# Handing scores to the maxima head by head, and turning the maxima in another bank, in an attention and feed-forward kernel on eight cores

## The chip, the cores and the metric

The kernel runs on all 8 cores of one Trainium2 chip; each core computes one of the 8 batch elements with the same program and shares nothing with the others. The metric is the device time of the slowest core in microseconds (us). Each core has TensorE (matrix products, PE in the rows), VectorE (DVE), ScalarE (ACT), GpSimd (POOL) and SyncE (SP), each with its own queue of instructions; they wait for one another by semaphores. TensorE writes its results into PSUM, which is used here as 8 banks of 128 partitions by 512 numbers.

## The reference

```python
# x: (8, 256, 256); 16 heads of 16; latent 64
q = x @ Wq;  c = x @ Wkv_down;  k = c @ Wk_up;  v = c @ Wv_up      # split into heads
q, k = rotary(q), rotary(k)                                        # on the last 12 of each head's 16
scores = einsum('bhqd,bhkd->bhqk', q, k) * 0.25                    # causal mask: -inf above the diagonal
out = einsum('bhqk,bhkd->bhqd', softmax(scores), v)
x = layernorm(x + out)
Wg, Wu, Wd = (w_int - 128) * scale                                 # int32 weights
h = silu(x @ Wg.T) * (x @ Wu.T);  y = h @ Wd.T                     # 256 -> 1024 -> 256
return layernorm(x + y)
```

## The kernel before, in words

A core holds 256 tokens in two tiles of 128. After the projections, q and k are rotated on VectorE and GpSimd, turned on TensorE and copied by ScalarE to `stack_t`, where each head has 32 of the 128 rows. The 16 heads go in 8 units of two heads: unit u has heads 2u and 2u + 1. Even units use the rows 0 to 63 of TensorE, odd units the rows 64 to 127, one head on 32 rows.

The softmax needs the maximum of every query's scores before the exponential. So scores are computed twice. `scores(u)` (L593) computes them with queries on the partitions into the banks `front[u % 2]`, one bank for a head. `maxima(u)` (L379) on VectorE adds the mask, negates and takes the minimum: four instructions a unit, each followed by a read of the accumulator, which puts the negated maximum into a spare column of `stack[0]`. For every group of four heads (two units) `turn_less(g)` (L619) turns this stack once more, with the negated maxima in it, into `ps_less`; ScalarE copies it to `less_t` (`move_less`, L270; the last group's copy is on VectorE, L425). `scores_t(u)` (L631) then computes the scores with keys on the partitions and the maximum already taken off, into `back[u % 2]`; `exponential(u)` (L266) follows on ScalarE, a causal mask on GpSimd (L233), and `weigh(g)` (L650) multiplies with v. `turn_output(g)` turns the result back after a copy by VectorE (`move_output`, groups 0 to 2) or ScalarE (group 3, L313).

Each engine works off its program in the written order. TensorE's is the list of calls from L673 to L725. `ps_less` lies in `back[0]`, in the columns behind those of the scores, so `turn_less` waits there for exponentials. `project_v` stands between `turn_less(0)` and `scores(3)` as one piece (L691), and the copy of v (L296) on ScalarE ahead of the first exponentials.

The `look` instructions (SEEN, L56) go over the integer weights once and count values too large for the short form of the product. Each is 512 or 1024 columns wide, on ScalarE (L281) or VectorE (L419). They need only the weights and must all be done before `ps_over` (L718), which stands behind `turn_output(3)` on TensorE and ahead of matmuls that only keep TensorE busy (L720) during the first norm. The feed-forward part follows from L728.

Of the kernel before, what the change touches and what calls it, by code (L numbers as in the profile page):

```python
# [8 lines left out]
ACT = mybir.ActivationFunctionType  # L9
# [9 lines left out]
P = 128  # L19
# [31 lines left out]
READS = 2 * UH  # L51
TCOL = S + P
# [3 lines left out]
SEEN = ((0, 0, 1024), (0, 1024, 1024), (1, 0, 512), (1, 512, 512), (1, 1024, 512), (1, 1536, 512),  # L56
# [5 lines left out]
def build(nc, x_tok, x_t, wq, wkv_down, wkv_up, rope_t, gate_w, up_w, down_w, gate_s, up_s, down_s, out):  # L62
    with ExitStack() as ctx:
# [70 lines left out]
        ps_less = back[0][:, :, TCOL:]  # L134
# [117 lines left out]
        def _(act):  # L252
# [23 lines left out]
            def look(first, end):  # L276

                for n in range(first, end):
                    w, at, size = SEEN[n]
                    act.wait_ge(ld_w[w], 16)  # L280
                    act.activation(low[w][:, at:at + size], raw[:, w, at:at + size].bitcast(U32), ACT.Relu,  # L281
                                   bias=largest[:], accum_out=over[:, n:n + 1]).then_inc(seen, 1)
# [10 lines left out]
            look(0, 1)  # L293
# [3 lines left out]
            look(2, 3)  # L297
            exponential(0)
            look(3, 4)
# [7 lines left out]
            look(1, 2)  # L307
            exponential(6)
            exponential(7)
            look(4, 6)  # L310

# [40 lines left out]
        def _(dve):  # L352
# [26 lines left out]
            def maxima(u):  # L379

                dve.wait_ge(s_done, u + 1)
# [47 lines left out]

            look(6)  # L430
            look(7)
            move_output(0)
# [99 lines left out]
        def _(pe):  # L532
# [31 lines left out]

            def turn_q(half):
# [27 lines left out]
            def scores(u):  # L593

                g = u // UH
                if u == 0:
                    pe.wait_ge(turned[1], 2)
                elif u == 1:
# [3 lines left out]
                if u == 0:  # L602
                    pe.wait_ge(q_moved[0], 1)
                    pe.wait_ge(k_moved[0], 1)
                elif u == UH:
# [4 lines left out]
                heads = range(UH * u, UH * (u + 1))  # L610
                for h in heads:
                    q, k, ps = stack_t[0][rows_of(h), g, :], stack_t[1][rows_of(h), g, :], front[u % 2][:, h % UH, :]
                    pe.matmul(ps[:, 0:P], q[:, 0:P], k[:, 0:P], start=True, stop=False, skip_group_check=True)  # L613
                for h in heads:
                    q, k, ps = stack_t[0][rows_of(h), g, :], stack_t[1][rows_of(h), g, :], front[u % 2][:, h % UH, :]
                    op = pe.matmul(ps[:, P:TCOL], q[:, P:S], k, start=False, stop=True, skip_group_check=True)  # L616
                op.then_inc(s_done, 1)
# [13 lines left out]
            def scores_t(u):  # L631
# [5 lines left out]
                elif u == 1:  # L637
                    pe.wait_ge(k_moved[1], 1)
                    pe.wait_ge(v_ready, 1)
# [10 lines left out]
            def weigh(g):  # L650
# [5 lines left out]

                pe.wait_ge(reduced, READS * (UNITS - 1 if g < 2 else UNITS))
                for t in range(TT):
# [24 lines left out]
            scores(0)  # L683
            scores(1)
# [12 lines left out]
            turn_less(1)  # L697
            scores(5)
            scores_t(2)
            scores(6)  # L700
            scores_t(3)
            turn_less(2)
            scores(7)
# [110 lines left out]
```

## Time and profile before

| | |
|---|---|
| median of 3 runs | 54.66 us (52.99 to 54.9) |
| the profiled execution | 53.4 us |
| span of its slowest core (core 4) | 51.5 us |
| spans of all cores | 50.1 to 51.5 us |
| busy: TensorE, VectorE, ScalarE, GpSimd | 43.2, 33.7, 29.2, 15.2 us |
| mean granted TensorE clock | 0.977 to 0.998 of full speed |
| VectorE's waits for scores ahead of maxima | 3.6 us in 4 waits |
| stretch of the scores (about 12 to 30 us): first maxima, last exponential's start | 12.81, 27.1 us |

The profile is one execution on the slowest core. Times count from the span's start. The records of matmuls overlap, since matmuls are pipelined, and their ends are modelled; an fp32 matmul has two records, for its two passes. In the rows L numbers are lines of the kernel before. A tile's name stands without its number: "first" is `front` and "back" is either of the `back` banks. In the timelines rows that follow one another with the same form are merged, with their count behind an x.

### The profile page before, as it was taken

How to read it: one execution, taken by the hardware profiler on the slowest of the kernel's cores; microseconds unless marked ns; L12 is line 12 of the kernel's file. 1: busy time of each engine (PE TensorE's matmuls, PEld its weight loads, DVE VectorE, ACT ScalarE, POOL GpSimd, SP SyncE). 2: the span in 40 equal slices, each digit the busy share in tenths (PEclk: the TensorE clock that was granted, in tenths of full speed). 3: DMA queues.
4: the chain of work that ended last, by engine and by line, in shares of the span. 5: the costliest groups of instructions: out<-in, count | busy, mean ns of one | idle time of the engine just before them, and what ended most of it. 6: DMA issues, size and time to landing. Idle time of an engine off the chain costs nothing.

```text
span 51.5 us, 1092 instructions; the slowest of 8 cores (50.1 to 51.5 us)
## 1 busy us (share of the span) xinstructions
PE 43.2 (84%) x382; PEld 31.6 (61%) x382; DVE 33.7 (65%) x142; ACT 29.2 (57%) x60; POOL 15.2 (29%) x30
## 2 busy tenths in 40 slices
PE   2997999988889969898999989989999999991000
PEld 1331769855657949596555434348999999990000
DVE  1880003950996597966899989681588885559930
ACT  0180020052596997589979795973678866950400
POOL 5400000799929359956708100000000000000000
PEclk9999999999999999999999999999999999999999
DMA  0389339999999960000000000000000000000033
GB/s 0 72 248 204 108 35 248 337 369 391 297 260 322 329 185 0 0 0 0 0 13 0 0 0 0 0 0 0 0 0 6 13 0 0 0 13 0 0 102 102
DMA packets 3766, 4.71 MB, mean 91 GB/s; under 512 B 752, under 2 KB 3184, under 8 KB 3760
## 3 DMA queue, kind: packets, MB, share of 16 engines
q1 hardware_dynamic: 3200, 4.23, 27.3%
q10 hardware_dynamic: 560, 0.39, 3.0%
q8 instruction: 4, 0.07, 0.5%
q14 instruction: 2, 0.02, 0.1%
HBM read 4.36 MB, written 0.26 MB: 90 GB/s over the span
## 4 chain that ended last, share of the span: by engine, by line
PE 65%; DVE 15%; DMA 8%; ACT 4%; issue 2%
PE back L740 16%; DVE negated L386 9%; DMA wd_sb<-wkv_down 8%; PE first L751 7%; PE first L661 6%; PE first L536 6%; PE back L545 4%; PE first L553 3%; PE first L616 3%; PE first L613 3%; PE back L627 3%; PE first L669 2%; PE back L643 2%; PE back L691 2%; DVE z L516 2%
## 5 line engine op out<-in xcount | busy, mean ns | idle before, releaser
L386 DVE CUSTOM_DVE_ANT_0 negated<-first,mask_sb 128x128 f32<-128x128 f32 (+1 forms) x32 | 9.3, 353 | 3.6 <-PE first L616 3.6
L268 ACT ACTIVATE pex<-back 128x768 f32<-128x768 f32 x8 | 6.3, 807 | 1.0 <-PE back L646 1.0
L740 PE MATMUL back<-x1t_high,w_high 128*128 128x256 f32 x32 | 6.5, 285 | 0.1
L740 PE MATMUL back<-x1t_low,w_high 128*128 128x256 f32 x32 | 6.5, 286 | 0.0
L218 POOL TENSOR_SCALAR w_high<-raw 128x1024 fp32r<-128x1024 int32 x6 | 6.2, 1049 | 1.0 <-DMA raw<-up_w 1.0
L237 POOL TENSOR_SCALAR_AFFINE_SELECT pex<-pex 128x512 f32<-128x512 f32 x8 | 5.1, 638 | 4.3 <-ACT pex L268 4.0
L487 DVE SCALAR_TENSOR_TENSOR hf<-back,us_sb,sg 128x256 f32<-128x256 f32 x8 | 3.9, 484 | 3.0 <-ACT sg L336 2.2
L336 ACT ACTIVATE sg<-back,gs_sb 128x256 f32<-128x256 f32 x8 | 3.8, 475 | 3.1 <-PE back L740 3.1
L740 PEld LDWEIGHTS back<-x1t_high,w_high 128*128 128x128 f32 x32 | 5.0, 192 | 0.6 <-DVE x1t_high L460 0.6
L281 ACT ACTIVATE w_low<-raw,largest 128x512 fp32r<-128x512 uint32 (+1 forms) x6 | 5.1, 860 | 0.0
L536 PE MATMUL back<-warm 128*128 128x512 bf16 x10 | 4.3, 589 | 1.0 <-DVE warm L353 1.0
L740 PEld LDWEIGHTS back<-x1t_low,w_high 128*128 128x128 f32 x32 | 5.0, 191 | 0.1
L225 POOL TENSOR_TENSOR stack<-stack,swp 128x96 f32<-128x96 f32 x8 | 2.8, 393 | 7.2 <-DVE swp L369 7.2
L643 PE MATMUL back<-less_t,stack_t 32*128 32x256 f32 x32 | 4.9, 424 | 0.0
L616 PE MATMUL first<-stack_t 32*128 32x256 f32 x32 | 4.3, 376 | 0.0
L367 DVE TENSOR_TENSOR stack<-first,rope_sb 128x256 f32<-128x256 f32 x3 | 1.3, 421 | 4.6 <-PE first L553 4.6
L263 ACT ACTIVATE stack_t<-back 128x512 f32<-128x512 f32 x2 | 1.2, 598 | 4.9 <-PE back L573 4.9
L613 PE MATMUL first<-stack_t 32*128 32x128 f32 x32 | 3.3, 307 | 0.7 <-ACT stack_t L287 0.4
L751 PE MATMUL first<-w_high,hid_high 128*128 128x256 f32 x16 | 3.7, 283 | 0.0
L751 PE MATMUL first<-w_high,hid_low 128*128 128x256 f32 x16 | 3.7, 283 | 0.0
L478 DVE TENSOR_TENSOR hid_low<-hf,hid_high 128x256 fp32r<-128x256 f32 x8 | 3.3, 416 | 0.2 <-ACT hid_high L329 0.2
L329 ACT ACTIVATE hid_high<-hf 128x256 fp32r<-128x256 f32 x8 | 3.3, 409 | 0.3 <-DVE hf L487 0.3
(92 smaller groups left out, 86.4 us busy)
## 6 DMA issues: line engine op xcount, KB each, us to landing
raw<-gate_w SPq DMA_DIRECT2D x1, 1024.0 KB, 7.3
raw<-up_w SPq DMA_DIRECT2D x1, 1024.0 KB, 10.0
raw<-down_w SPq DMA_DIRECT2D x1, 1024.0 KB, 13.0
xt_sb<-x_t SPq DMA_DIRECT2D x1, 256.0 KB, 3.8
wq_sb<-wq ACTq DMA_DIRECT2D x2, 128.0 KB, 4.1
res<-x_tok SPq DMA_DIRECT2D x1, 256.0 KB, 13.2
out<-z SPq DMA_DIRECT2D x2, 128.0 KB, 1.7
wd_sb<-wkv_down ACTq DMA_DIRECT2D x1, 128.0 KB, 4.0
```

The costliest lines, as they stand in the source:

```text
L218: pool.tensor_scalar(high[w][:, cols], raw[:, w, cols], -ZERO_POINT, 1.0, ALU.add, ALU.mult)\
L237: pool.affine_select(out=blocks, in_=blocks, compare_op=ALU.is_ge, fill=0.0, base=0, pattern=[[0, UH * TT], [1, P]], channel_multiplier=-1 ...
L268: act.activation(pex[u][:, :, 0:TCOL], back[u % 2][:, :, 0:TCOL], ACT.Exp, scale=SCORE_SCALE).then_inc(exp_done, 1)
L281: act.activation(low[w][:, at:at + size], raw[:, w, at:at + size].bitcast(U32), ACT.Relu, bias=largest[:], accum_out=over[:, n:n + 1]).the ...
L386: dve.tensor_tensor_reduce(out=negated[:, u % 2, t, hh, 0:mask.shape[1]], in0=front[u % 2][:, hh, of], in1=mask, scale=-1.0, scalar=-MASKE ...
L487: dve.scalar_tensor_tensor(out=hf[f % 4][:], in0=ps_u[f % 2], scalar=us_sb[:, f:f + 1], in1=sg[f % 2][:], op0=ALU.mult, op1=ALU.mult).then ...
L536: pe.matmul(at, warm[:].to_broadcast([P, P]), warm[:].to_broadcast([P, 512]), start=True, stop=True)
L613: pe.matmul(ps[:, 0:P], q[:, 0:P], k[:, 0:P], start=True, stop=False, skip_group_check=True)
L616: op = pe.matmul(ps[:, P:TCOL], q[:, P:S], k, start=False, stop=True, skip_group_check=True)
L643: pe.matmul(ps[:, 0:S], k[:, 0:P], q, start=True, stop=False, skip_group_check=True)
L740: op = pe.matmul(ps[f % 2], w[wp][:, k, f * P:(f + 1) * P], x1t[xp][:, k, :], start=(m == 0), stop=(m == len(todo) - 1))
L751: op = pe.matmul(ps_y[t], hid[xp][:, f, t * P:(t + 1) * P], w_down[wp][:, f, :], start=(f == 0 and m == 0), stop=(f == KF - 1 and m == len ...
```

## The change

The scores and the maxima are handed over by single heads: `scores(u, n)` computes one head (both of its blocks one after the other) and raises the semaphore, `maxima(u)` waits for each head, and a head's bank is free as soon as this head's two maxima of the unit two earlier are done. In odd units the second head comes first. `ps_less` moves from `back[0]` to the bank of the first head (hh = 0) of the odd units, so `turn_less` waits for no exponential, and an odd unit's scores of that head wait until ScalarE has copied `less_t`. `project_v` is two calls: one ahead of the first scores, one behind `scores(3, 1)`. Of the looks, the first of 1024 columns becomes two of 512; ScalarE does these two ahead of the first exponential and the 1024 wide one and two of 512 behind the last; VectorE has six instead of four.

```diff
-SEEN = ((0, 0, 1024), (0, 1024, 1024), (1, 0, 512), (1, 512, 512), (1, 1024, 512), (1, 1536, 512),
+SEEN = ((0, 0, 512), (0, 512, 512), (0, 1024, 1024), (1, 0, 512), (1, 512, 512), (1, 1024, 512), (1, 1536, 512),
...
+def heads_in_turn(u):
+    return (0, 1) if u % 2 == 0 else (1, 0)
...
-        ps_less = back[0][:, :, TCOL:]
+        ps_less = front[1][:, 0, 0:S].rearrange("p (t n) -> p t n", t=TT)
...
-            look(2, 3)
+            look(1)
             exponential(0)
-            look(3, 4)
             move_less(1)
...
             exponential(5)
-            look(1, 2)
             exponential(6)
             exponential(7)
-            look(4, 6)
-
+            look(2)
+            look(3)
+            look(4)
             act.wait_ge(pv_done, GROUPS)
...
-                for t, of, mask in ((0, slice(0, P), mask_sb[:, P:]), (1, slice(P, TCOL), mask_sb[:])):
-                    for hh in range(UH):
+                for n, hh in enumerate(heads_in_turn(u)):
+                    dve.wait_ge(s_done, UH * u + n + 1)
+                    for t, of, mask in ((0, slice(0, P), mask_sb[:, P:]), (1, slice(P, TCOL), mask_sb[:])):
...
+            look(5)
             look(6)
+            move_output(0)
             look(7)
-            move_output(0)
             look(8)
             move_output(1)
             look(9)
-
             move_output(2)
+            look(10)
...
+            def project_v(t):
+
+                pe.wait_ge(turned[1], 4)
+                pe.matmul(ps_v[:, t, :], c_sb[:, t * P:(t + 1) * P], wkv_sb[:, E:], start=True, stop=True)\
+                  .then_inc(v_done, 1)
...
-            def scores(u):
+            def scores(u, n):
-
-                g = u // UH
+
+                g, hh = u // UH, heads_in_turn(u)[n]
...
-                    pe.wait_ge(reduced, READS * (u - 1))
...
+                    pe.wait_ge(reduced, READS * (u - 2) + 2 * (n + 1))
+                if u % 2 == 1 and u >= 3 and hh == 0:
+                    pe.wait_ge(less_ready, u // 2)
...
             def turn_less(g):
 
                 pe.wait_ge(reduced, READS * UH * (g + 1))
-                if g >= 1:
-                    pe.wait_ge(exp_done, UH * g - 1)
-                else:
-                    pe.wait_ge(q_moved[1], 1)
...
-            scores(2)
+            scores(2, 0)
+            scores(2, 1)
+            scores(3, 0)
             turn_less(0)
-            pe.wait_ge(turned[1], 4)
-            for t in range(TT):
-                pe.matmul(ps_v[:, t, :], c_sb[:, t * P:(t + 1) * P], wkv_sb[:, E:], start=True, stop=True)\
-                  .then_inc(v_done, 1)
-            scores(3)
+            scores(3, 1)
+            project_v(1)
             scores_t(0)
-            scores(4)
+            scores(4, 0)
+            scores(4, 1)
             scores_t(1)
+            scores(5, 0)
             turn_less(1)
-            scores(5)
+            scores(5, 1)
             scores_t(2)
...
```

On TensorE, from `turn_less(0)` to `scores_t(0)`, before (L627 is `turn_less`, L691 `project_v`, L613 and L616 the two blocks of scores, L643 and L646 those of the turned scores):

```order
L627 MATMUL back0<-ident,stack0 128x128 [waits q_moved1,reduced]
L627 MATMUL back0<-ident,stack0 128x128
L691 MATMUL back1<-wkv_sb,c_sb 128x256 [waits k_turned]
L691 MATMUL back1<-wkv_sb,c_sb 128x256
L613 MATMUL first4<-stack_t1,stack_t0 128x128 [waits reduced]
L613 MATMUL first4<-stack_t1,stack_t0 128x128
L616 MATMUL first4<-stack_t1,stack_t0 128x256 x2
L643 MATMUL back0<-less_t,stack_t1 128x256 [waits less_ready]
```

And the same place now (L630 is `turn_less`, L571 `project_v`, L622 and L623 the scores of one head, L648 the turned scores):

```order
L622 MATMUL first4<-stack_t1,stack_t0 128x128 [waits reduced]
L623 MATMUL first4<-stack_t1,stack_t0 128x256
L630 MATMUL first4<-ident,stack0 128x128 [waits reduced]
L630 MATMUL first4<-ident,stack0 128x128
L622 MATMUL first4<-stack_t1,stack_t0 128x128 [waits less_ready,reduced]
L623 MATMUL first4<-stack_t1,stack_t0 128x256
L571 MATMUL back1<-wkv_sb,c_sb 128x256 [waits k_turned]
L648 MATMUL back0<-less_t,stack_t1 128x256 [waits q_moved1,less_ready]
```

One head of unit 3 stands ahead of `turn_less(0)`; the other, behind it, now waits for `less_ready`, and v's second part has gone from ahead of it to behind it. The same order of one head, `turn_less`, other head comes back for units 5 and 7.

On ScalarE, from exponential 3 to the output copy of the last group, before (L281 is a look, L268 an exponential, L313 the output copy):

```order
L268 ACTIVATE pex3<-back1 128x2x384 [waits t_done]
L268 ACTIVATE pex4<-back0 128x2x384 [waits t_done]
L268 ACTIVATE pex5<-back1 128x2x384 [waits t_done]
L281 ACTIVATE w_low0,over<-raw,largest 128x1024 [waits ld_w0]
L268 ACTIVATE pex6<-back0 128x2x384 [waits t_done]
L268 ACTIVATE pex7<-back1 128x2x384 [waits t_done]
L281 ACTIVATE w_low1,over<-raw,largest 128x512 [waits ld_w1] x2
L313 ACTIVATE o_sb<-first4 128x256 [waits pv_done]
```

And now (L284 is a look, L272 an exponential, L315 the output copy):

```order
L272 ACTIVATE pex3<-back1 128x2x384 [waits t_done]
L272 ACTIVATE pex4<-back0 128x2x384 [waits t_done]
L272 ACTIVATE pex5<-back1 128x2x384 [waits t_done]
L272 ACTIVATE pex6<-back0 128x2x384 [waits t_done]
L272 ACTIVATE pex7<-back1 128x2x384 [waits t_done]
L284 ACTIVATE w_low0,over<-raw,largest 128x1024 [waits ld_w0]
L284 ACTIVATE w_low1,over<-raw,largest 128x512 [waits ld_w1] x2
L315 ACTIVATE o_sb<-first4 128x256 [waits pv_done]
```

The 1024 wide look has moved from ahead of exponential 6 to behind exponential 7, where three looks now stand ahead of the output copy instead of two.

## Rows read from the trace of the kernel before

**Rows 1.** The page's first line, core 4.

```profile
span 51.5 us, 1092 instructions; the slowest of 8 cores (50.1 to 51.5 us)
```

**Rows 2.** The chain of waits in order of time: start us, us, what.

```profile
23.32 0.82 ACT pex L268
24.14 0.14 issue
24.28 0.41 PE back L627 x2
```

**Rows 3.** VectorE's timeline: start us, us, line, operation, count, [idle before <-releaser].

```profile
13.93 0.28 DVE L386 CUSTOM_DVE_ANT_0 negated<-first,mask_sb 128x128 f32<-128x128 f32 x1
...
17.38 0.29 DVE L386 CUSTOM_DVE_ANT_0 negated<-first,mask_sb 128x128 f32<-128x128 f32 x1 [1.14 <-PE first L616]
...
18.50 0.28 DVE L386 CUSTOM_DVE_ANT_0 negated<-first,mask_sb 128x128 f32<-128x128 f32 x1
...
22.78 0.29 DVE L386 CUSTOM_DVE_ANT_0 negated<-first,mask_sb 128x128 f32<-128x128 f32 x1 [0.41 <-PE first L616]
...
23.90 0.08 DVE L386 DVE_READ_ACCUMULATOR2_ANT stack<- 128x1 f32 x1
...
25.07 0.68 DVE L419 TENSOR_SCALAR_CACHE_REDUCE w_low<-raw 128x512 fp32r<-128x512 uint32 x1
...
26.27 0.42 DVE L428 COPY o_sb<-first 128x256 f32<-128x256 f32 x1
...
28.67 0.26 DVE L395 RECIPROCAL rinv<-first 128x16 f32<-128x16 f32 x1
...
30.45 0.26 DVE L395 RECIPROCAL rinv<-first 128x16 f32<-128x16 f32 x1 [0.21 <-PE first L669]
```

**Rows 4.** Waits: engine, line, releaser: us in total, times, longest us.

```profile
DVE negated L386 <- PE first L616: 3.6, 4, 1.8
```

**Rows 5.** TensorE's timeline from turn_less(0) to the scores of unit 4.

```profile
15.17 0.44 PE L627 MATMUL back<-ident,stack 128*128 128x128 f32 x2 [0.19 <-DVE stack L386]
15.45 1.03 PE L691 MATMUL back<-wkv_sb,c_sb 128*128 128x256 f32 x4
16.41 0.38 PE L613 MATMUL first<-stack_t 32*128 32x128 f32 x2
16.43 0.48 PE L643 MATMUL back<-less_t,stack_t 32*128 32x256 f32 x2
...
16.95 0.38 PE L616 MATMUL first<-stack_t 32*128 32x256 f32 x2
...
17.19 0.28 PE L613 MATMUL first<-stack_t 32*128 32x128 f32 x2
...
17.63 0.38 PE L616 MATMUL first<-stack_t 32*128 32x256 f32 x2
```

**Rows 6.** ScalarE's timeline: copies, exponentials and looks.

```profile
14.46 1.15 ACT L281 ACTIVATE w_low<-raw,largest 128x1024 fp32r<-128x1024 uint32 x1
...
15.65 0.38 ACT L273 ACTIVATE less_t<-back 128x256 f32<-128x256 f32 x1
16.51 0.60 ACT L296 ACTIVATE v_aug<-back 128x512 f32<-128x512 f32 x1 [0.48 <-PE back L691]
...
21.91 0.39 ACT L273 ACTIVATE less_t<-back 128x256 f32<-128x256 f32 x1 [0.59 <-PE back L627]
22.19 0.80 ACT L268 ACTIVATE pex<-back 128x768 f32<-128x768 f32 x1
...
26.36 1.51 ACT L268 ACTIVATE pex<-back 128x768 f32<-128x768 f32 x2 [0.32 <-PE back L646]
27.76 0.72 ACT L281 ACTIVATE w_low<-raw,largest 128x512 fp32r<-128x512 uint32 x1
...
28.46 0.72 ACT L281 ACTIVATE w_low<-raw,largest 128x512 fp32r<-128x512 uint32 x1
...
29.54 0.38 ACT L313 ACTIVATE o_sb<-first 128x256 f32<-128x256 f32 x1 [0.27 <-PE first L661]
```

More of the change, by code:

```diff
@@ L274, in move_less, with look @@
                     .then_inc(less_ready, 1)
[L276 to L282, printed above, removed]
+            def look(n):
+                w, at, size = SEEN[n]
+                act.wait_ge(ld_w[w], 16)
+                act.activation(low[w][:, at:at + size], raw[:, w, at:at + size].bitcast(U32), ACT.Relu,
+                               bias=largest[:], accum_out=over[:, n:n + 1]).then_inc(seen, 1)
             move_q(0)
@@ L292, in _ @@
                 .then_inc(k_moved[1], 1)
-            look(0, 1)
+            look(0)
             move_less(0)
@@ L379, in maxima @@
             def maxima(u):
-                dve.wait_ge(s_done, u + 1)
                 if u == 0:
                     dve.wait_ge(consts, 2)
-                for t, of, mask in ((0, slice(0, P), mask_sb[:, P:]), (1, slice(P, TCOL), mask_sb[:])):
-                    for hh in range(UH):
+                for n, hh in enumerate(heads_in_turn(u)):
+                    dve.wait_ge(s_done, UH * u + n + 1)
+                    for t, of, mask in ((0, slice(0, P), mask_sb[:, P:]), (1, slice(P, TCOL), mask_sb[:])):
                         dve.tensor_tensor_reduce(out=negated[:, u % 2, t, hh, 0:mask.shape[1]],
@@ L591, in rows_of @@
                 return slice(h % GH * LANES, (h % GH + 1) * LANES)
-            def scores(u):
-                g = u // UH
+            def scores(u, n):
+                g, hh = u // UH, heads_in_turn(u)[n]
                 if u == 0:
                     pe.wait_ge(turned[1], 2)
+                    pe.wait_ge(q_moved[0], 1)
+                    pe.wait_ge(k_moved[0], 1)
                 elif u == 1:
@@ L600, in scores @@
                 else:
-                    pe.wait_ge(reduced, READS * (u - 1))
[L602 to L605, printed above, removed]
+                    pe.wait_ge(reduced, READS * (u - 2) + 2 * (n + 1))
+                if u % 2 == 1 and u >= 3 and hh == 0:
+                    pe.wait_ge(less_ready, u // 2)
+                if u == UH:
                     pe.wait_ge(k_moved[0], 2)
@@ L609, in scores @@
                     pe.wait_ge(k_moved[1], 1)
[L610 to L617, printed above, removed]
+                rows = rows_of(UH * u + hh)
+                q, k, ps = stack_t[0][rows, g, :], stack_t[1][rows, g, :], front[u % 2][:, hh, :]
+                pe.matmul(ps[:, 0:P], q[:, 0:P], k[:, 0:P], start=True, stop=False, skip_group_check=True)
+                pe.matmul(ps[:, P:TCOL], q[:, P:S], k, start=False, stop=True, skip_group_check=True)\
+                  .then_inc(s_done, 1)
             def turn_less(g):
                 pe.wait_ge(reduced, READS * UH * (g + 1))
-                if g >= 1:
-                    pe.wait_ge(exp_done, UH * g - 1)
-                else:
-                    pe.wait_ge(q_moved[1], 1)
                 for t in range(TT):
@@ L636, in scores_t @@
                     pe.wait_ge(exp_done, u - 1)
-                elif u == 1:
+                elif u == 0:
+                    pe.wait_ge(q_moved[1], 1)
+                else:
                     pe.wait_ge(k_moved[1], 1)
@@ L657, in weigh @@
                 pe.wait_ge(reduced, READS * (UNITS - 1 if g < 2 else UNITS))
+                if g == 2:
+                    pe.wait_ge(less_ready, GROUPS)
                 for t in range(TT):
@@ L682, in _ @@
             turn_k(0)
-            scores(0)
-            scores(1)
+            project_v(0)
+            scores(0, 0)
+            scores(0, 1)
+            scores(1, 0)
+            scores(1, 1)
             turn_q(1)
             turn_k(1)
-            scores(2)
+            scores(2, 0)
+            scores(2, 1)
+            scores(3, 0)
             turn_less(0)
-            pe.wait_ge(turned[1], 4)
-            for t in range(TT):
-                pe.matmul(ps_v[:, t, :], c_sb[:, t * P:(t + 1) * P], wkv_sb[:, E:], start=True, stop=True)\
-                  .then_inc(v_done, 1)
-            scores(3)
+            scores(3, 1)
+            project_v(1)
             scores_t(0)
-            scores(4)
+            scores(4, 0)
+            scores(4, 1)
             scores_t(1)
+            scores(5, 0)
             turn_less(1)
-            scores(5)
+            scores(5, 1)
             scores_t(2)
-            scores(6)
+            scores(6, 0)
+            scores(6, 1)
             scores_t(3)
+            scores(7, 0)
             turn_less(2)
-            scores(7)
+            scores(7, 1)
             scores_t(4)
```

## The prediction, made before the result was known

> **What bounds the kernel now.** I read the page first: the slowest core spans 51.5 us [rows 1], and its profiled execution took 53.4 us, so 1.9 us lie around the span. The sum below is made against 53.4 us. That is 1.26 us under the shown median of 54.66 us and within the runs' spread (52.99 to 54.9 us). Next the chain of waits: between 12 and 30 us it goes back and forth between VectorE's maxima, TensorE and the exponentials; the reader is to see that TensorE takes up turn_less(3) 0.14 us after an exponential ends [rows 2]. From here S(u) is a unit's scores, T(u) its turned scores, u0 to u7 the units.
>
> Then VectorE's timeline. A unit of maxima takes 1.12 us (17.38 to 18.50), half of one 0.56 us; u4 starts at 18.50, and u7, begun at 22.78, ends with its last accumulator at 23.90 + 0.08 = 23.98 us [rows 3]. Between units VectorE waited for scores 3.6 us in four waits, the longest 1.8 us before u0, so 1.8 us in the other three [rows 4]: this is what the change aims at. TensorE's timeline gives the prices and ScalarE's the position of the looks [rows 5, 6].
>
> **Prices from these rows.** A unit's scores sent to an idle TensorE start VectorE 0.97 us later (16.41 to 17.38) and are recorded for 0.92 us (16.41 to 16.95 + 0.38); a full-array instruction may start 0.07 us before the recorded end of what is ahead (15.45 + 1.03 against 16.41), so 0.85 us after such scores [rows 3, 5]. The two heads lie on different 32 rows and run side by side; one head alone has the same four passes on its own rows, so I give it the same 0.97 us. Behind T(0) on the same rows S(4) started 0.76 us later (16.43 to 17.19) and its record ended 0.82 us after that [rows 5]; 0.05 us more until VectorE has it. From the start of a turn_less to ScalarE's copy 0.48 us (15.17 to 15.65), the copy 0.38, and ScalarE to TensorE 0.14 us [rows 2, 5, 6]: 1.00 us. VectorE to TensorE: u1 ends at 13.93 + 1.12 + 0.08 = 15.13, turn_less(0) starts at 15.17: 0.04 us, which I round to 0.05 [rows 3, 5].
>
> **The change part by part.**
>
> *v in two parts.* project_v(0) falls between turn_k(0) and the first scores, where TensorE waits for ScalarE's copies of k. Half of the 0.96 us from project_v to the scores behind it (15.45 to 16.41 [rows 5]) fits that wait; I cost it at nothing. Were the cover gone, it would be 0.5 us.
>
> *Start of the stretch.* S(3, first head) may now start when u1's first head is reduced: 13.93 + 0.56 + 0.08 + 0.05 = 14.62. It runs ahead of turn_less(0), which needs the whole array and so moves from 15.17 to 14.62 + 0.85 = 15.47. The bank of turn_less is now the bank of S(3)'s second head, so that head waits for ScalarE's copy: 15.47 + 1.00 = 16.47. Everything behind it in TensorE's order waits too: project_v(1), T(0), S(4). Before, project_v ran during the copy [rows 5]. Now project_v(1) starts at 16.47 + 0.85 = 17.32; its two passes cost half of the 0.96 us between L691 and S(3), with rounding 0.53 us for the two and the change of tiling, so T(0) is at 17.85 (16.43 before), S(4) at 18.61, and VectorE sees S(4) at 18.61 + 0.82 + 0.05 = 19.48. Meanwhile VectorE ends u3 sooner: its second head arrives at 16.47 + 0.97 = 17.44 and is done at 18.00. But u4 starts at 19.48 instead of 18.50: **0.98 us late**.
>
> *v.* ScalarE's copy of v began 1.06 us after project_v's first pass (15.45 to 16.51) with four passes; with two, 0.63 us: 17.32 + 0.63 = 17.95. It takes 0.60, and 0.14 more to TensorE: T(1) at 18.69. S(5, first head) follows on the same rows at 19.45, recorded to 20.27; turn_less(1) at 20.20; ScalarE's copy at 20.68; S(5, second head) and T(2) at 21.20.
>
> *The steady period.* Before, turn_less, S(odd) and T stood in that order and S(odd) covered the copy. Now S(odd, second head) waits for the copy and holds T and S(even) behind it. Before, the two periods from u3 to u7 took 22.78 - 17.38 = 5.40 us, 2.70 each [rows 3]. Now, two units a period: exp(1) follows the copy (20.68 + 0.28, the step from one copy to the next exponential [rows 6]) at 20.96, ends 21.76, frees T(3) at 21.90; S(7, first) at 22.66, recorded to 23.48; turn_less(2) at 23.41, copy 23.89, S(7, second) at 24.41. The period is 24.41 - 21.20 = 3.21 us. The second head of u7 reaches VectorE at 25.38, is done at 26.02, and turn_less(3) starts at 26.07. It no longer waits for exp(4), which gave 24.28 before [rows 2]; that saves at most 0.3 us and is in this chain. So turn_less(3), weigh(0), T(6) and exp(6) come **1.79 us late**: exp(6) at 28.15 instead of 26.36 [rows 6].
>
> *The looks.* The 1024-column look stood between exp(5) and exp(6), where ScalarE waited for TensorE; there it cost nothing. Now it follows exp(7) with two of 512: 1.19 us (14.46 to 15.65) + 0.70 + 0.70 (27.76 to 28.46). Behind them in ScalarE's queue waits the copy of the last group's output, which turn_output(3), the second reciprocal and the norm wait for. From exp(6) to this copy it was 26.36 to 29.54 = 3.18 us, 0.27 of it a wait for weigh(3). Now it is two exponentials (27.76 - 26.36 = 1.40) + 2.59 = 3.99 us: **0.81 us more**. mask(7) and weigh(3) move with exp(7) and end before it.
>
> *Two more looks on VectorE.* Two looks cost 1.20 us (25.07 to 26.27). VectorE's line up to the first reciprocal gets 28.67 - 25.07 = 3.60 + 1.20 us, and it starts 1.79 us later with the copy of less: 28.67 + 1.79 + 1.20 = 31.66; pair 0 took from there to 30.45 less the 0.21 us waited [rows 3], 1.57 us, so it ends at about 33.2. The second reciprocal, at 30.45 before, comes at 30.45 + 2.60 = 33.05 by ScalarE's path. So at most 0.2 us; I take none, and leave it in the range.
>
> *Sum.* 1.79 + 0.81 = 2.60 us, and the rest follows unchanged: 53.4 + 2.6 = **56.0 us**, 4.9% more. Bounds: no loss from the start of the stretch (-0.98) and a period of 2.70 as now (-0.51) give 54.5; 0.1 us more in each of six handovers and VectorE's 0.2 give 56.8. Set on the median instead of the profiled execution it is 57.3 us.
>
> **A rule against the rows.** S(3)'s last passes started at 16.95 us, but T(0), behind them in the program and on other rows, started at 16.43 [rows 5]: matmuls on different rows overtake each other, and I let them. The Trainium skill, in "PSUM — Partial Sum Buffer", section "Engine vs sequencer instructions", says that "MATMULs start and complete in program order". By that rule the new order by head would be dear, as the next rival works out.
>
> **Rivals.**
> 1. *Matmuls start in program order.* A head's four passes now stand together; S(even, second head) and the T behind it would start only with the fourth pass of the head ahead, 16.95 - 16.41 = 0.54 us later each, so about 0.9 us for each of three periods: 56.0 + 2.7 = 58.7 us. The rows of 16.43 and 16.95 speak against it. Chance 0.04.
> 2. *The stretch keeps its length; only the looks cost.* If the second head's wait for the copy is made up by the earlier first heads, 53.4 + 0.81 = 54.2 us (+1.5%). For it: VectorE has a head in hand more often. Against: T and S(even) stand behind the wait. Chance 0.13.
> 3. *Not slower: the maxima run through.* If each head is there when VectorE comes to it, the 1.8 us of waits go [rows 4] and the looks take back 0.81: 52.4 us. The place is S(4): VectorE must have it by 18.00, the end of u3; it decides at T(0)'s start, which would have to be near 16.4 as before, hence S(3, second head) must not wait for a copy at 16.47. For it: turn_less needs no exponential any more. Against: the copy's 1.00 us is in the rows and nothing stands ahead of it to cover it. Chance 0.07, split evenly about -2%.
>
> **Numbers.** The forecast holds 0.76. Faster or slower by over 2% is about what a measurement can tell from no change, 1.07 us here. Faster: half of rival 3, 0.04. Within 2%: the other half, rival 2, 0.16. Slower: 0.80. The range 54.1 to 57.9 us takes in the bounds of the sum, most of the step to the median, and rival 2; it leaves out rivals 1 and 3 and the top of the step.
>
> **What would show it.** In the profile of the changed kernel: S(3, second head) about 1.0 us after turn_less(0) starts, with TensorE idle in between; VectorE idle for about 1.5 us before u4 and 0.9 to 1.0 us in the middle of u5 and of u7; u7 ending near 26.0 us on this core; about 3.2 us between turn_less(1) and turn_less(2); exp(6) near 28.1 us; and ScalarE's output copy starting right behind a look, without a wait. It is wrong if the idle time before u4 is under 0.3 us, if turn_less(3) starts before 24.5 us, or if the output copy still waits for weigh(3).

## The result, and the profile after

The changed kernel takes 64.4 us (median of 4 runs, 63.99 to 65.92) against 53.83 us before (52.94 to 54.9); the ratio is 1.211 (95% interval 1.199 to 1.223). Ratios here and below compare fast runs alone (here 63.99 and 64.27 us with 52.94 and 52.99 us), since most kernels also have runs in a slower state. Forecast were 56.0 us and a range up to 57.9 us: the direction came as forecast, the size did not. The loss is 10.6 us instead of 2.6.

The page of the changed kernel (core 1, profiled execution 65.92 us), where [rows 1] has the span of before: span, busy times, and in 40 slices TensorE's busy tenths and granted clock.

```profile
span 64.2 us, 1097 instructions; the slowest of 8 cores (60.1 to 64.2 us)
...
PE 54.3 (85%) x382; PEld 38.4 (60%) x382; DVE 35.2 (55%) x146; ACT 28.3 (44%) x58; POOL 15.2 (24%) x30
...
PE   3981999999969996999699999999799999998000
...
PEclk9999999999995555555555555999999999999998
```

The last line is the result. From the 13th to the 25th slice TensorE was granted half its clock, 1.2 instead of 2.4 GHz. Its busy line tells nothing of it: 85% of the span, as before (84%), since the same 382 matmuls take longer (54.3 us instead of 43.2). The other engines have little more to do: VectorE is busy for 35.2 us (33.7 before; the two looks more were priced at 1.2), ScalarE for 28.3 (29.2).

All eight cores show it. Mean granted clocks were 0.82 to 0.85 (0.977 to 0.998 before); it fell between 16.0 and 20.0 us and came back between 34.5 and 39.9 us. Core 1 began its scores about 2 us later than six of the others (turn_less(0) at 17.25 against 14.51 to 15.10 us), so I read core 4 (span 60.7 us) from here; its clock was at 0.5 from 18.35 to 35.42 us. Its stretches: length, busy us of TensorE, of its weight loads, of VectorE, ScalarE and GpSimd (count of each), then the granted clock, DMA share, GB/s.

```profile
12.00:16.00 4.00, 3.54 (x30) 2.46 (x22) 3.56 (x27) 2.17 (x5) 3.64 (x4) 1.00 1.04 303
16.00:20.00 4.00, 3.90 (x31) 3.16 (x32) 1.28 (x9) 2.00 (x4) 0.28 (x1) 0.79 0.29 90
20.00:24.00 4.00, 3.44 (x20) 2.35 (x18) 1.63 (x12) 1.08 (x2) 2.23 (x4) 0.50 0.00 0
24.00:28.00 4.00, 3.64 (x27) 2.50 (x22) 2.48 (x16) 1.13 (x3) 1.43 (x2) 0.50 0.00 0
```

TensorE's timeline on this core, to be held against [rows 5] (L630 is turn_less, L622 and L623 the scores of one head, L571 v's second part, L648 turned scores):

```profile
15.10 0.44 PE L630 MATMUL first<-ident,stack 128*128 128x128 f32 x2
16.10 0.46 PE L622 MATMUL first<-stack_t 32*128 32x128 f32 x2 [0.56 <-DVE stack L388]
16.40 0.59 PE L623 MATMUL first<-stack_t 32*128 32x256 f32 x2
16.92 0.70 PE L571 MATMUL back<-wkv_sb,c_sb 128*128 128x256 f32 x2
17.55 0.70 PE L648 MATMUL back<-less_t,stack_t 32*128 32x256 f32 x4
...
21.26 0.69 PE L630 MATMUL first<-ident,stack 128*128 128x128 f32 x2
22.51 0.55 PE L622 MATMUL first<-stack_t 32*128 32x128 f32 x1 [0.56 <-ACT less_t L277]
...
26.95 0.69 PE L630 MATMUL first<-ident,stack 128*128 128x128 f32 x2
28.20 0.55 PE L622 MATMUL first<-stack_t 32*128 32x128 f32 x1 [0.56 <-ACT less_t L277]
```

Until the clock fell, the forecast chain stands there step by step: unit 3's second head 1.00 us after turn_less(0) (1.00 forecast), v 0.82 us behind it (0.85), T(0) 0.63 us behind v (0.53). In the 3.3 us from 15.10 us to the fall at 18.35 us TensorE had two transpositions, one head on 32 of its 128 rows, half of v, and two heads of T(0) on 64 rows (unit 3's first head ran just before). Before, the 3.0 us from 15.17 us held the transpositions, all of v and four units' worth of scores on all rows: S(3), T(0) and S(4) in [rows 5], and T(1), which ended at 18.17 us there:

```profile
17.25 0.48 PE L643 MATMUL back<-less_t,stack_t 32*128 32x256 f32 x2
...
17.76 0.41 PE L646 MATMUL back<-less_t,stack_t 32*128 32x128 f32 x4
```

From turn_less(1) to turn_less(2) it then took 26.95 - 21.26 = 5.69 us instead of the forecast 3.21.

VectorE's waits before units 3 (second head), 4 and 5 (second head), from its timeline, against [rows 3, 4]:

```profile
17.03 0.29 DVE L388 CUSTOM_DVE_ANT_0 negated<-first,mask_sb 128x128 f32<-128x128 f32 x1 [0.61 <-PE first L623]
...
19.79 0.29 DVE L388 CUSTOM_DVE_ANT_0 negated<-first,mask_sb 128x128 f32<-128x128 f32 x1 [2.11 <-PE first L623]
...
24.17 0.29 DVE L388 CUSTOM_DVE_ANT_0 negated<-first,mask_sb 128x128 f32<-128x128 f32 x1 [2.16 <-PE first L623]
```

In all VectorE waits 10.2 us for scores on this core (3.6 before). The looks, last, on ScalarE, against [rows 6]:

```profile
34.76 1.51 ACT L272 ACTIVATE pex<-back 128x768 f32<-128x768 f32 x2 [2.80 <-PE back L651]
36.16 1.15 ACT L284 ACTIVATE w_low<-raw,largest 128x1024 fp32r<-128x1024 uint32 x1
...
38.70 0.37 ACT L315 ACTIVATE o_sb<-first 128x256 f32<-128x256 f32 x1
```

From exp(6) to the output copy 3.94 us (3.99 forecast, 3.18 before), and the copy starts without a wait, as forecast.

### The profile page after: what moved, and what is told of

Its sections match the earlier page's. It is cut to its first block, busy times and chain, and to the rows that moved or that the text cites. A ratio compares the mean times of both kernels' runs of the same rounds, so it can differ in the third digit from the quotient of the medians.

```text
span 64.2 us, 1097 instructions; the slowest of 8 cores (60.1 to 64.2 us)
## 1 busy us (share of the span) xinstructions
PE 54.3 (85%) x382; PEld 38.4 (60%) x382; DVE 35.2 (55%) x146; ACT 28.3 (44%) x58; POOL 15.2 (24%) x30
## 4 chain that ended last, share of the span: by engine, by line
PE 67%; DVE 17%; DMA 8%; ACT 2%; issue 2%
PE back L753 13%; DMA wd_sb<-wkv_down 8%; PE first L623 8%; PE first L622 6%; PE back L648 6%; PE first L764 6%; PE first L668 6%; DVE negated L388 5%; PE back L651 4%; PE back L548 3%; PE first L556 3%; PE first L630 3%; PE back L571 2%; DVE res L410 1%; PE back L539 1%
## 5 line engine op out<-in xcount | busy, mean ns | idle before, releaser
L623 PE MATMUL first<-stack_t 32*128 32x256 f32 x32 | 9.4, 502 | 0.0
L272 ACT ACTIVATE pex<-back 128x768 f32<-128x768 f32 x8 | 6.4, 809 | 5.9 <-PE back L651 5.9
L648 PE MATMUL back<-less_t,stack_t 32*128 32x256 f32 x32 | 8.5, 703 | 0.0
L622 PE MATMUL first<-stack_t 32*128 32x128 f32 x32 | 6.7, 383 | 1.7 <-ACT less_t L277 1.1
L622 PEld LDWEIGHTS first<-stack_t 32*128 32x128 f32 x32 | 5.1, 250 | 3.2 <-DVE stack L388 2.8
L651 PEld LDWEIGHTS back<-less_t,stack_t 32*128 32x128 f32 x32 | 5.3, 330 | 0.6
L623 PEld LDWEIGHTS first<-stack_t 32*128 32x128 f32 x32 | 5.2, 258 | 0.0
L651 PE MATMUL back<-less_t,stack_t 32*128 32x128 f32 x32 | 5.0, 416 | 0.0
L668 PE MATMUL first<-pex,v_aug 128*17 128x256 f32 (+1 forms) x64 | 4.8, 432 | 0.0
L648 PEld LDWEIGHTS back<-less_t,stack_t 32*128 32x128 f32 x32 | 4.1, 308 | 0.9 <-issue 0.9
```

The source lines that it names most:

```text
L272: act.activation(pex[u][:, :, 0:TCOL], back[u % 2][:, :, 0:TCOL], ACT.Exp, scale=SCORE_SCALE).then_inc(exp_done, 1)
L648: pe.matmul(ps[:, 0:S], k[:, 0:P], q, start=True, stop=False, skip_group_check=True)
L651: op = pe.matmul(ps[:, S:TCOL], k[:, P:S], q[:, P:S], start=False, stop=True, skip_group_check=True)
L668: op = pe.matmul(ps_o[g][hh * VP:hh * VP + VW, t * P:S], v_aug[:, t, g * GH + hh, :], w[:, 0:S] if t == 0 else w[:, S:TCOL], start=(t == 0 ...
```

## The experiments

Times are medians; "before" was run on the same chip in the same call. Clocks are means over a core's span. In these profiles about 0.97 to 1.0 is a core that kept its clock until 47 us or later (near the end it falls in nearly every one), 0.95 one that also lost it for 3.4 us, beginning between 24 and 27 us, and 0.82 to 0.93 one that lost it at about 16 to 20 us, for 6.8 us or more.

| kernel | us | before, us | granted clocks of the profiled execution |
|---|---|---|---|
| fill3 | 57.8 | 54.42 | 0.97 to 1.00 on all cores |
| fill_first | 57.31 | 53.19 | 0.985 to 0.998 on seven, 0.948 on one |
| fill_later | 60.89 | 53.19 | 0.90 to 0.93 on six, 0.99 on two |
| v_ahead | 55.6 | 53.19 | 0.97 to 1.00 on seven, 0.951 on one |
| bank_back | 62.27 | 54.42 | 0.83 on one, 0.95 on two, 0.97 to 1.00 on five |
| bank_only | 54.84 | 53.19 | 0.97 to 1.00 on seven, 0.956 on one |
| heads_only | 53.36 | 53.19 | 0.975 to 0.997 on all |
| v_behind | 54.18 | 53.19 | 0.97 to 1.00 on all |
| bank_v_behind | 61.44 | 53.2 | 0.83 to 0.88 on four, 0.99 on four |
| looks_only | 54.61 | 54.42 | 0.97 to 0.99 on all |
| v_ahead_looks | 56.88 | 53.2 | 0.975 to 0.99 on six, 0.953 and 0.955 on two |
| v_only | 53.69 | 54.42 | 0.98 to 1.00 on all |
| v_pockets | 52.52 | 53.19 | 0.97 to 1.00 on all |
| v_less3 | 52.61 | 53.19 | 0.97 to 0.99 on all |

### Is the clock the loss? Work in the waits: fill3

```diff
             turn_less(0)
+            fill(3, 3)      # 3 bf16 matmuls of 512 columns into back[0], free there
             scores(3, 1)
...                          # the same behind turn_less(1) and turn_less(2)
```

> The changed kernel with nothing moved, but three matmuls of 512 bf16 columns (0.22 us each at the full clock) behind turn_less(0), (1) and (2), in the place where TensorE waits for the copy of the turned maxima; they write into a bank that is free there. Theory A (the waits for that copy empty TensorE, the granted clock falls to 0.5 for 17 to 20 us, and this is what comes on top of the forecast 2.6 us): the clock stays at 1.0 up to the end of the feed-forward part on most cores, spans of 53.5 to 55 us, time 55.5 to 57 us. Rival B (the order by single heads alone lowers TensorE's work so far that the clock falls, whatever stands in the waits): the clock still falls, time 62 us or more.

The clock stayed up on all cores until 51 us, spans were 53.8 to 54.4 us on six and 56.3 us on two, the median 57.8 us, 0.8 us over what I expected. The two long cores began their scores 2.65 us late (turn_less(0) at 17.32 and 17.34 us, 14.67 us on core 0): that lies ahead of the changed stretch. Nine matmuls that compute nothing win back 6.6 us. So most of the loss is the clock. At the full clock the forecast chain could be read in whole: on core 0 VectorE waited 1.49, 0.97 and 0.92 us before u4 and in u5 and u7 (forecast about 1.5, and 0.9 to 1.0). Rival B fell.

### Which wait matters: fill_first and fill_later

```diff
             turn_less(0)
+            fill(3, 3)      # fill_first: here alone; fill_later: behind turn_less(1) and (2) alone
             scores(3, 1)
```

> The changed kernel with the three filling matmuls behind turn_less(0) alone, none behind turn_less(1) and (2). If the start of the stretch decides (rival C): as with all three, clock 1.0 on most cores, 56 to 58 us. If each wait counts by itself (theory A): the clock falls later, near unit 5, 61 us or more.

> The changed kernel with the three filling matmuls behind turn_less(1) and turn_less(2) and none behind turn_less(0). Theory C: the clock falls at 16 to 20 us as in the changed kernel, before the filled places are reached, 62 us or more. Rival A: half of the waits filled, the clock stays on most cores, under 60 us.

Filling the first wait alone kept the clock past 20 us on every core of the profiled execution (median 57.31 us); one core lost it for 3.4 us at 25.2 us. In the other three runs four, four and one core had a mean clock of about 0.95 too, so the open waits of units 5 and 7 can cost some clock by themselves, but later and for less time. On core 0, at the full clock, the three turn_less and VectorE's waits:

```profile
14.91 0.44 PE L630 MATMUL first<-ident,stack 128*128 128x128 f32 x2
...
19.77 0.44 PE L630 MATMUL first<-ident,stack 128*128 128x128 f32 x2
...
23.17 0.44 PE L630 MATMUL first<-ident,stack 128*128 128x128 f32 x2
```

```profile
19.02 0.29 DVE L388 CUSTOM_DVE_ANT_0 negated<-first,mask_sb 128x128 f32<-128x128 f32 x1 [1.49 <-PE first L623]
...
21.69 0.29 DVE L388 CUSTOM_DVE_ANT_0 negated<-first,mask_sb 128x128 f32<-128x128 f32 x1 [0.92 <-PE first L623]
...
25.10 0.29 DVE L388 CUSTOM_DVE_ANT_0 negated<-first,mask_sb 128x128 f32<-128x128 f32 x1 [0.87 <-PE first L623]
```

With the later waits filled instead, the clock fell between 16.3 and 18.7 us on six of eight cores. But it came back at 24.3 to 26.6 us, some ten microseconds sooner than in the changed kernel. The median, 60.89 us, lies between the two theories' times. Core 4 in stretches (columns as above):

```profile
16.00:20.00 4.00, 4.00 (x31) 3.23 (x30) 1.23 (x9) 2.00 (x4) 2.79 (x4) 0.68 0.79 250
20.00:24.00 4.00, 3.78 (x18) 2.09 (x19) 1.26 (x10) 1.08 (x2) 2.09 (x3) 0.50 0.00 0
24.00:28.00 4.00, 4.00 (x48) 3.08 (x47) 2.73 (x19) 2.12 (x4) 1.57 (x3) 0.97 0.00 0
```

So the start of the stretch decides whether the clock falls at 16 to 20 us (theory C), and what stands in the waits of units 5 and 7 decides how long it stays down. Neither theory had the second half.

### The cause inside the start: v_ahead

```diff
             turn_less(0)
+            project_v(1)
             scores(3, 1)
-            project_v(1)
             scores_t(0)
```

> The changed kernel with one line moved: v's second part goes ahead of the second head of unit 3, into the wait for the copy, where the whole of it stood before the change. Bank, single heads, waits of units 5 and 7 and looks stay. Theory C (the clock falls at the start of the stretch, where the wait for the copy and v behind it leave TensorE little to do): the clock stays at 1.0 on most cores, and unit 4 reaches VectorE about 1.0 us earlier than in the changed kernel at the full clock: spans near 53 us, time 54.5 to 56 us. Rival A (the waits of units 5 and 7 pull the clock down as well): a stretch at 0.5 that begins behind 20 us, 60 us or more.

One line moved takes the changed kernel from 64.4 to 55.6 us (ratio to before 1.029, 1.025 to 1.032). On core 0, TensorE from turn_less(0) on:

```profile
14.72 0.44 PE L630 MATMUL first<-ident,stack 128*128 128x128 f32 x2
14.99 0.60 PE L571 MATMUL back<-wkv_sb,c_sb 128*128 128x256 f32 x2
15.72 0.34 PE L622 MATMUL first<-stack_t 32*128 32x128 f32 x1
15.85 0.49 PE L648 MATMUL back<-less_t,stack_t 32*128 32x256 f32 x2
15.91 0.27 PE L622 MATMUL first<-stack_t 32*128 32x128 f32 x1
...
18.13 0.44 PE L630 MATMUL first<-ident,stack 128*128 128x128 f32 x2
19.13 0.46 PE L622 MATMUL first<-stack_t 32*128 32x128 f32 x2 [0.56 <-ACT less_t L277]
```

VectorE starts u4 there without a recorded wait:

```profile
17.43 0.29 DVE L388 CUSTOM_DVE_ANT_0 negated<-first,mask_sb 128x128 f32<-128x128 f32 x1
```

The wait of 1.00 us behind turn_less(0) is still there, but v lies in it, and unit 3's second head and T(0) run side by side again. Behind turn_less(1) the wait stands open, and seven cores keep their clock (spans 51.7 to 52.6 us). The eighth (55.9 us) began its scores 2.24 us late and lost the clock for 3.4 us at 26.6 us. At the full clock this move alone is worth about 1.5 us of span (fill_first 53.3 to 54.1 us on the six cores that neither began late nor lost the clock), more than the 1.0 expected.

### One part at a time: bank_back, bank_only, heads_only, v_behind, bank_v_behind

```diff
-        ps_less = front[1][:, 0, 0:S].rearrange("p (t n) -> p t n", t=TT)
+        ps_less = back[0][:, :, TCOL:]          # bank_back: in the changed kernel
...
-                if u % 2 == 1 and u >= 3 and hh == 0:
-                    pe.wait_ge(less_ready, u // 2)
...                                              # turn_less waits for exponentials, as before
```

> The changed kernel with the turned maxima back in back[0], as before the change: turn_less waits for exponentials again, the second head of an odd unit no longer for the copy. Heads handed over singly, v in two parts and the looks stay as changed. Theory A: no wait inside an odd unit, the clock stays at 1.0, and the time is that of before, plus 0.8 us of looks, less what is left of the 1.8 us of VectorE's waits: 53 to 55 us. Rival B (by head alone): the clock falls here too, 58 us or more.

With the wait for the copy gone and v still behind unit 3's second head, the profiled execution has one core that lost its clock at 16.1 us and seven that kept it past 20 us (two of these lost it for 3.4 us at about 25 us):

```profile
core 1: 60.7 us, clock 0.829
core 2: 53.0 us, clock 0.972
```

In four of five runs one to three cores were so, and not always the same ones: 61.89 to 63.01 us, 56.48 us in the fifth. My expectation that no wait means no fall was wrong. On the same chip the kernel before had one run of seven (56.08 us) with two cores at 0.84, so a part of this may be the chip's; those cores' spans were 54.1 and 54.4 us, though, and 60.0 to 61.3 us here.

At the full clock, on core 2, turn_less(0) and the start of u4:

```profile
14.73 0.44 PE L632 MATMUL back<-ident,stack 128*128 128x128 f32 x2
```

```profile
18.19 0.29 DVE L388 CUSTOM_DVE_ANT_0 negated<-first,mask_sb 128x128 f32<-128x128 f32 x1 [1.49 <-PE first L621]
```

VectorE waits the same 1.49 us here, but it has u3 done sooner: from turn_less(0) to u4 it takes 3.46 us, 4.11 us in fill_first (14.91 to 19.02) and 2.71 us in v_ahead (14.72 to 17.43). So u4 comes 0.65 us sooner when the wait for the copy goes, and 1.40 us sooner when v goes into that wait: v's place is the larger cause of the late u4.

```diff
+                if u % 2 == 1 and u >= 3:
+                    pe.wait_ge(less_ready, u // 2)      # bank_only: the kernel before, ps_less in front[1]
```

> The kernel before with the turned maxima alone moved to the bank of the odd units: the scores of units 3, 5 and 7 (both heads) wait for the copy; for unit 3 project_v covers the wait, for 5 and 7 nothing does. At the full clock units 5 and 7 start 0.66 us later each (a turn_less to its scores 1.00 us instead of 0.34), less 0.3 us at turn_less(3): about 1.0 us more. Theory A: these two waits pull the clock down on some cores: 58 us or more. Rival C (what pulls it down is the start of the stretch, around 15 to 19 us, where only half of TensorE's rows have work): the clock stays at 1.0, 54.3 to 55.5 us.

54.84 us; the clock was up past 20 us on all cores (rival C). Core 5 lost it for 3.4 us at 24.4 us, and two of the other three runs had two cores each at 0.95 to 0.96, so theory A has a small part too. The wait is there as priced: on core 0 turn_less(1) at 18.34, its unit's scores at 19.34 us.

```diff
-            scores(4)
+            scores(4, 0)
+            scores(4, 1)      # heads_only: every unit so, VectorE waits for each head
```

> The kernel before with the hand-over by single heads alone: one head's scores after the other, VectorE waits for each head, a head's bank is free by itself; order of the steps, bank of the turned maxima, v and looks as before. Theory A (the clock fell because TensorE waits for the copy inside odd units, and at v behind them): clock 1.0 on all cores, time that of before within 0.4 us. Rival B (by head alone is enough for the clock to fall): a stretch at 0.5 on one core or more, 58 us or more.

Ratio 1.004 (1.000 to 1.008): the hand-over by single heads, in the order of before, neither gains nor loses. VectorE's three waits were 1.13, 0.27 and 0.41 us on core 0, those of before.

```diff
             turn_less(0)
+            scores(3)
             pe.wait_ge(turned[1], 4)
             ...               # project_v, both parts
-            scores(3)         # v_behind
```

> The kernel before with project_v, whole, moved behind the scores of unit 3; nothing waits for a copy there that did not before. At the full clock the turned scores of unit 0 and the scores of unit 4 come 0.3 to 0.9 us later: 53.5 to 54.5 us. If v behind the scores is enough for the clock to fall: a stretch at 0.5 on some cores, 58 us or more; if the wait for the copy is needed as well: clock 1.0 throughout.

Ratio 1.020 (1.016 to 1.023), the clock up on all cores until 49 us: v behind the scores costs its time, and alone does not pull the clock down.

> The kernel before, units whole and looks as before, with the two edits that meet at the start of the stretch: the turned maxima in the odd units' bank (the scores of units 3, 5 and 7 wait for the copy) and project_v, whole, behind the scores of unit 3 instead of in the wait. Each of the two alone left the clock at 1.0 until 20 us on all cores. Theory C (the two together empty TensorE at 15 to 20 us): the clock falls to 0.5 there on most cores, 58 us or more. Rival D (the hand-over by single heads, with unit 3's first head ahead of turn_less(0), is needed as well): clock 1.0, and the time the sum of the two alone, 55 to 57 us.

This is bank_only and v_behind together. Four cores of the profiled execution lost the clock between 15.8 and 17.2 us, four did not; the first four cores:

```profile
core 0: 60.2 us, clock 0.830
core 1: 53.7 us, clock 0.996
core 2: 56.5 us, clock 0.882
core 3: 53.1 us, clock 0.996
```

In all four runs some cores fell, two to six by their mean clocks under 0.9, and which ones changed from run to run: 61.44 us. So single heads are not needed. In the changed kernel more cores fell, at least six in each of the four runs and all eight in one of them; whether the single heads do that is not shown, since v in two parts, the looks and the chip differ as well. With units whole, the open wait and v behind it bring the clock down together, and neither does it alone; with single heads v behind the head was enough on one to three cores (bank_back).

### The looks: looks_only and v_ahead_looks

```diff
             exponential(5)
-            look(1, 2)
             exponential(6)
             exponential(7)
-            look(4, 6)
+            look(2)
+            look(3)
+            look(4)      # looks_only: with SEEN and VectorE's looks as changed
```

> The kernel before with the looks of the change alone. The forecast's term: ScalarE's output copy comes 0.8 us later behind three looks, 0.8 us more (+1.5%), clock as before. Rival: the looks are hidden beside weigh and the masks, under 0.3 us.

> The changed kernel with v's second part ahead of unit 3's second head and the looks as before the change (10 looks, the 1024 wide one between exponentials 5 and 6). The looks were forecast at 0.81 us, and alone on the kernel before they cost about 0.6 us: against v ahead with the changed looks 0.5 to 0.8 us less, about 1.5% over the kernel before, clock 1.0 at the start. Rival: the maxima come later in this order, exponential 6 as well, and the 1024 wide look is not hidden: under 0.3 us less.

Alone the looks bring the two lowest runs to 53.66 and 53.99 us against 53.13 to 53.3 us for the three lowest of before, about 0.6 us; the medians (54.61 against 54.42 us) cannot tell it. Undone in v_ahead (this is v_ahead_looks), the step is plain on ScalarE, core 0. First v_ahead, with the changed looks, then v_ahead_looks, with those of before (L272 the pair of exponentials 6 and 7, L315 and L317 the output copy):

```profile
26.43 1.51 ACT L272 ACTIVATE pex<-back 128x768 f32<-128x768 f32 x2 [1.14 <-PE back L651]
...
30.37 0.37 ACT L315 ACTIVATE o_sb<-first 128x256 f32<-128x256 f32 x1
```

```profile
26.86 1.51 ACT L272 ACTIVATE pex<-back 128x768 f32<-128x768 f32 x2
...
30.04 0.38 ACT L317 ACTIVATE o_sb<-first 128x256 f32<-128x256 f32 x1 [0.27 <-PE first L669]
```

3.94 against 3.18 us: 0.76 us on the path. The time of this kernel does not show it: its median is 56.88 us, above v_ahead's 55.6 us, and its lowest run 54.95 us, above v_ahead's 54.49 us, though its spans at the full clock are 51.5 to 52.3 us. The run of 54.95 us is the profiled one, with two cores that lost the clock for 3.4 us at 24.2 us. Each of the other three runs has one core of 55.1 to 55.3 us with a clock of 0.956 to 0.958; that is like the late core of v_ahead (55.9 us, 0.951), but no trace of these runs shows it.

### What is worth keeping: v_only, v_pockets, v_less3

```diff
             turn_k(0)
+            project_v(0)
             scores(0)
...
             turn_k(1)
+            project_v(1)      # v_only: left behind turn_less(0); v_pockets: here
             scores(2)
```

> The kernel before with v in two parts alone: the first part ahead of the first scores, the second where both stood. The forecast cost the first part at nothing; then VectorE's wait of 1.14 us ahead of unit 3 shrinks by half of project_v, 0.4 us, and the time by 0.2 to 0.4 us. Rival: the first part delays the first scores by up to 0.4 us, and nothing is won.

> The kernel before with v in two parts, the first ahead of the first scores as in the change, the second behind turn_k(1), where TensorE waits 0.24 to 0.4 us for u0's maxima; nothing but turn_less(0) then stands ahead of unit 3's scores. Scores of unit 3 reach VectorE about 0.5 us earlier than with the second part in its old place, and nearly 1 us earlier than before: 0.8 to 0.9 us less than before, clock 1.0. Rival: u4 then waits, since T(0) still comes only after the copy at 16.2 us: no more than the 0.45 us of v in two parts alone.

> The kernel before with v in the two gaps (ahead of the first scores and behind turn_k(1)), and of the bank's move only what concerns the last group: turn_less(3) goes to the odd units' bank, which is free once unit 7 is reduced, and no longer waits for exponential 4. That wait ended 0.3 us behind the maxima. Expected 0.2 to 0.3 us less than with v in the gaps alone, 1.2 to 1.6% under the kernel before. Rival: exp(6) then waits for the 1024 wide look, and nothing is won over v in the gaps.

VectorE's wait before u3, 1.14 us in [rows 3], is 0.71 us with v in two parts (53.69 against 54.42 us; the two lowest runs 52.93 and 52.70 against 53.13 to 53.3, 0.4 us) and 0.15 us with both parts in gaps. In v_pockets u5 waits 0.46 us instead. It takes 52.52 us, ratio 0.990 (0.984 to 0.996): about 0.5 us, not the 0.8 to 0.9 expected. v_less3 also gives turn_less(3) alone the odd units' bank: 52.61 us, ratio 0.984 (0.980 to 0.987), lowest run 52.03 us. It beats both kernels, the one before by 1.6%. Against v_pockets it is 0.6% by these ratios, but in another call, so that step is not shown.

## Why the prediction was wrong

*The step that failed* is the last of the sum, "the rest follows unchanged". Every duration in the working was taken from rows at the granted clock 1.0, and I let them stand for a kernel in which TensorE waits more: what the clock would cost stood in the sum as nothing, without a reason. No rival named the clock, and no range held a lower one. The period from turn_less(1) to turn_less(2), which I put at 3.21 us, took 5.69 us at 0.5 (core 4) and 3.40 us at 1.0 (fill_first, core 0). The falls last 17.1 to 20.5 us on the cores of the profiled execution and add some 6 to 9 us to spans that are 53.3 to 54.1 us without them (fill_first).

*The sum of 2.6 us* held for a core that kept its clock. In the changed kernel's own runs two cores did: one of 53.6 us at 0.992, one of 53.9 us at 0.991, against 50.1 to 51.5 us before, 2.9 us over the middle of those.

*The start* came nearly as worked out. From turn_less(0) to u4 the forecast chain takes 19.48 - 15.47 = 4.01 us; fill_first took 4.11 us. Both causes that it strings together are there: without the second head's wait for the copy (bank_back) it is 0.65 us less, with v in that wait instead of behind it (v_ahead) 1.40 us less. The step from v to T(0) took 0.63 instead of 0.53 us. The 0.07 us taken off for overlap was read where scores follow v, not where v follows scores; the step that it gave, 0.85 us, measured 0.82.

*The steady period* was mis-sized by 0.2 us: 3.40 instead of 3.21 us on fill_first, core 0, where nothing is filled into that period. With the 0.1 us of the start this makes up about the 0.3 us by which the cores that kept their clock are longer than the sum.

*The looks* cost 0.76 us on the path to the output copy, 0.81 forecast. *Two more looks on VectorE* were put at no cost; the path through ScalarE, as forecast, explains the step, and no run separates them. *v's first part* costs nothing that a run shows, as forecast: v_only, which moves that part alone, is faster.

*The rivals.* Rival 1, matmuls in strict program order, did not come: in v_ahead T(0) started at 15.85 us, ahead of a record (15.91 us) of the head that stands before it in the program. The traces so disagree with the rule cited from the Trainium skill, "PSUM — Partial Sum Buffer", section "Engine vs sequencer instructions", and the measurement decides. Its 58.7 us was the nearest of my cases to the result, by another mechanism. Rivals 2 and 3 fell: VectorE waits at u4, u5 and u7.

*Of the signs I named*, the open 1.00 us behind turn_less(0) and the output copy without a wait came. Exp(6) near 28.1 us came on cores with the clock only (27.72 us on fill3, core 0, whose first maxima came at 12.01 instead of 12.81 us); on core 4 it came at 34.76 us.

*A rule that bears on the failed step.* "TensorE: Matmul & The Clock Gate" in the Trainium skill, section "HAM oscillation — how this bites in real kernels", describes a matmul kernel in which TensorE falls back to the slow clock in its wait for each next slice of data and so starts every burst slow, on top of the waits. The traces here agree with it in part: waits with little work between them did bring the clock down to 0.5. But these waits are for a copy on the chip, the matmul records stand still for only 0.56 us at a time (core 4), and the clock fell once and stayed down for 17.1 to 20.5 us.

## What to carry to other kernels

Before a sum is made from rows, look at what the change does to TensorE's work per stretch, not only to the chain: if it opens waits there and puts narrow matmuls between them, give "the clock falls" a chance and a price, with the matmuls from that place on at their rows of the low clock (here 0.69 instead of 0.44 us for turn_less, 1.06 instead of 0.59 us for the last two passes of a head, and 5.69 instead of 3.40 us for a period). Look at the granted clock first in every profile; the busy share cannot show it (85% with the clock down, 84% with it up). When a step must wait for a copy, put independent work of the same engine into the wait, here half of v: it brought 64.4 us down to 55.6 us, more than any other edit to the changed kernel.

## What was not expected of the hardware

- The fall is not the same on all cores of one run: with the same program, bank_v_behind had four cores at 0.99 and four at 0.83 to 0.88, others in the next run. What decides which core falls is not shown. A time of the slowest of eight cores takes the worst of them.
- Once down, the clock stayed down for 17.1 to 20.5 us in the changed kernel although TensorE was recorded as busy nearly throughout (3.44 and 3.64 of 4 us from 20 to 28 us on core 4), and for 7 to 10 us where the later waits were filled.
- A 32-row head alone occupies TensorE about as long as two heads side by side. The sum took this over from one row, and it held: its records stand from 16.10 to 16.99 us (core 4, 16.40 + 0.59), 0.89 us, those of two from 16.41 to 17.33 us, 0.92 us [rows 5].
